# A state-space block and a gated feed-forward block on one core: feed-forward weights turned beside the first tiles, row vectors turned on TensorE, the norms' scalar chain on GpSimd, and other half steps and PSUM banks

### What does this kernel compute?

```python
xz = x @ W_in + b_in; xh, z = split(xz, 2)
xh = silu(conv4_causal(xh) + conv_b)
Bmat = (xh @ W_x + b_x)[..., 16:]
delta = softplus(xh @ W_dt + b_dt)
# for each token: h = exp(delta * A) * h + delta * B * xh; ys = h.sum over the 16 states
y = (ys + xh * D) * silu(z)
x = layernorm(x + y @ W_out + b_out)
h = silu((x @ w1.T) * s1) * ((x @ w2.T) * s2)
h = gelu((h @ h1.T) * sh1); h = gelu((h @ h2.T) * sh2)
x = layernorm(x + (h @ w3.T) * s3)
```

### Which lines change?

1. The block ahead of the tiles is gone. The first period's list begins at once, and each of 44 turns of four 128 x 128 blocks (before: 52 turns of up to four) has a half step and one of the four banks, from age -20 to 52 of the first tile: turned on PE, copied to one of 8 `kept` buffers on ACT, compared on DVE, stored by SP five half steps later. The flag is made at ages 52 to 54, and the engines branch on it after the first period (and not ahead of the first tile). There the feed-forward weights' ring is first filled, after the last stores have landed.
2. Eight row vectors are loaded as 48 contiguous rows, turned by one TensorE transpose and copied to `vec`; `b_in`, `s1` and the others are views of it. The other weights are loaded in the order of their use, each with a semaphore that its first user waits for.
3. In both norms the five small DVE operations (variance plus epsilon, and a Newton step on its inverse root) go: ACT makes 4(v+eps) and its logarithm, GpSimd does six small multiplications and subtractions (`SCALE`, `SCALE2`).
4. Before a scan, DVE now waits for the buffer of `h` between the two scans of a half step for the next half step's, instead of ahead of both.
5. All tables of half steps and `BANK` have other values. DVE's `SCALE` entries (46, 76, `SCALE2` 153) go; GpSimd has them at 53, 77 and 163.
6. Where the rounding would lose something, the matmuls take the weights as plain fp32 in place of a second part. That path is not taken with this input's weights.

```diff
+TURN_AT = ((-20, -19, -19), (-19, -18, -18), (-18, -17, -17), (-17, -16, -16), (-16, -15, -15), (-15, -14, -14),
+           (-14, -13, -13), (-12, -11, -11), (-11, -10, -10), (-9, -8, -8), (-8, -7, -7), (-6, -5, -5), (-5, -4, -4),
+           (-3, -2, -2), (-2, -1, -1), (-1, 0, 0), (0, 1, 1), (1, 2, 2), (4, 5, 5), (5, 6, 6), (7, 8, 8), (8, 9, 9),
+           (10, 11, 11), (11, 12, 12), (13, 14, 14), (15, 16, 16), (17, 18, 18), (19, 20, 20), (21, 22, 22),
+           (23, 24, 24), (25, 26, 26), (31, 32, 32), (32, 33, 33), (38, 39, 39), (39, 40, 40), (40, 41, 41),
+           (41, 42, 42), (42, 43, 43), (43, 44, 44), (44, 45, 45), (45, 46, 46), (47, 48, 48), (49, 50, 50),
...
+TURN_BANK = (2, 1, 0, 2, 1, 0, 3, 0, 3, 2, 3, 2, 3, 1, 3, 2, 1, 0, 0, 3, 0, 3, 0, 3, 2, 3, 2, 0, 2, 0, 3, 2, 3, 3, 0, 2,
+             3, 1, 2, 0, 1, 2, 0, 3)
...
 PE_AT = {
-    ("XT", 0): -35, ("Y01", 0): 22, ("Y23", 0): 36, ("FX", 0): 50, ("DT01", 0): -11, ("DT23", 0): -4,
...
+    ("XT", 0): -32, ("Y01", 0): 30, ("Y23", 0): 36, ("FX", 0): 60, ("DT01", 0): -13, ("DT23", 0): 2, ("OUT", 0): 37,
...
-        weight_loads = [
-            (w_in[:], m_in["W_in"].rearrange("(k p) n -> p k n", p=P)),
-            (w_dt[:], m_in["W_dt"].rearrange("(k p) n -> p k n", p=P)),
-            (w_b[:], m_in["W_x"].rearrange("(k p) n -> p k n", p=P)[:, :, NS:2 * NS]),
...
-            (b_in[:], m_in["b_in"].rearrange("(k p) -> p k", p=P)),
-            (conv_w[:], m_in["conv_w"].rearrange("(k p) o t -> p k (o t)", p=P)),
-            (conv_b[:], m_in["conv_b"].rearrange("(k p) -> p k", p=P)),
-            (b_dt[:], m_in["b_dt"].rearrange("(k p) -> p k", p=P)),
-            (d_skip[:], m_in["D"].rearrange("(k p) -> p k", p=P)),
...
+            sp.dma_start(x_tok[:, 0], x[0, 0:T, :].rearrange("(c p) d -> p c d", p=P)).then_inc(x_loaded[0], 16)
+            for (name, n), lo in zip(ROWS, at):
+                src = (f_in if name in f_in else m_in)[name].rearrange("(k p) -> k p", p=P)
+                sp.dma_start(rows[lo:lo + n, :], src).then_inc(rows_in, 16)
+            sp.dma_start(w_in[:], m_in["W_in"].rearrange("(k p) n -> p k n", p=P)).then_inc(w_in_in, 16)
+            for dst, src in ((conv_w[:], m_in["conv_w"].rearrange("(k p) o t -> p k (o t)", p=P)),
+                             (a_neg[:], m_in["A_log"].rearrange("(k p) n -> p k n", p=P)),
+                             (b_b[:], m_in["b_x"].rearrange("(n o) -> n o", o=1)[NS:2 * NS, :])):
+                sp.dma_start(dst, src, allow_slow_non_contiguous=True).then_inc(small_in, 16)
+            sp.dma_start(w_b[:], m_in["W_x"].rearrange("(k p) n -> p k n", p=P)[:, :, NS:2 * NS]).then_inc(w_dt_in, 16)
+            sp.dma_start(w_dt[:], m_in["W_dt"].rearrange("(k p) n -> p k n", p=P)).then_inc(w_dt_in, 16)
+            sp.dma_start(x_tok[:, 1], x[1, 0:T, :].rearrange("(c p) d -> p c d", p=P)).then_inc(x_loaded[1], 16)
...
+            for i in range(STAGES):
+                load_piece(i)
+            sp.dma_start(w_out[:], m_in["W_out"].rearrange("(k p) n -> p k n", p=P)).then_inc(late_in, 16)
...
+                if not begin:
+                    for p in range(FIRST, 1):
+                        period(p)
...
+            program(0, 0)
+            for t1 in range(TURNS - KEPT, TURNS):
+                sp.wait_ge(kept_stored[t1 % KEPT], stored_count(t1))
+            by_flag(sp, lambda exact: program(exact, 1))
...
+            def scale_rows(tile, made, k, link, mean, ready, count):
+
+
+                pool.wait_ge(made, 3 * k + 3)
+                nc.gpsimd.tensor_tensor(tile[:, 1], tile[:, 2], tile[:, 2], ALU.mult).then_inc(link, 1)
+                pool.wait_ge(link, 5 * k + 1)
+                nc.gpsimd.tensor_tensor(tile[:, 1], tile[:, 1], tile[:, 0], ALU.mult).then_inc(link, 1)
+                pool.wait_ge(link, 5 * k + 2)
+                nc.gpsimd.tensor_tensor(tile[:, 1], three[:, 0:count], tile[:, 1], ALU.subtract).then_inc(link, 1)
+                pool.wait_ge(link, 5 * k + 3)
+                nc.gpsimd.tensor_tensor(tile[:, 3], tile[:, 1], tile[:, 2], ALU.mult).then_inc(link, 1)
+                pool.wait_ge(link, 5 * k + 4)
+                nc.gpsimd.tensor_tensor(tile[:, 4], mean, tile[:, 3], ALU.mult).then_inc(link, 1)
+                pool.wait_ge(link, 5 * k + 5)
...
-                act.wait_ge(var_ready, n + 1)
-                nc.scalar.activation(rs[:, 1], rs[:, 0], ACT.Ln).then_inc(rs_ln, 1)
-                act.wait_ge(rs_ln, 2 * n + 1)
+                act.wait_ge(var_ready, TB * n + TB)
+                nc.scalar.activation(rs[:, 1], mv[:, :, 1], ACT.Ln, bias=eps4[:], scale=4.0).then_inc(rs_ln, 1)
+                nc.scalar.activation(rs[:, 0], mv[:, :, 1], ACT.Identity, bias=eps4[:], scale=4.0).then_inc(rs_ln, 1)
+                act.wait_ge(rs_ln, 3 * n + 2)
...
+            def keep_turn(t):
+                src = wait_full_once(act, t + 1)
+                if t >= KEPT:
+                    act.wait_ge(kept_stored[t % KEPT], stored_count(t - KEPT))
+                nc.scalar.copy(kept[:, t % KEPT, :], src[:]).then_inc(rounded, 1)
...
+            pe.wait_ge(ident_ready, 1)
+            pe.wait_ge(rows_in, 16 * len(ROWS))
+            nc.tensor.transpose(claim_once(0)[:, 0:NROWS], rows[:], ident[0:NROWS, 0:NROWS]
+                                ).then_inc(full[ONCE[0][1]], 1)
+
+            def turn_weights(t):
+                i, k0 = turns[t]
+                pe.wait_ge(staged[i % STAGES], 16 * (i // STAGES + 1))
+                dst = claim_once(t + 1)
+                for j in range(4):
+                    mm = nc.tensor.transpose(dst[:, j * P:(j + 1) * P],
+                                             stage[:, i % STAGES, (k0 + j) * P:(k0 + j + 1) * P], ident[:])
+                mm.then_inc(full[ONCE[t + 1][1]], 1)
...
+            def compare_turn(t):
+                dve.wait_ge(rounded, t + 1)
+                if t >= 2:
+                    dve.wait_ge(freed[ONCE[t - 1][1]], uses_once(t - 1))
+                nc.vector.scalar_tensor_tensor(junk[:, t % 2, :], bank[ONCE[t + 1][1]][:], 0.0,
+                                               kept[:, t % KEPT, :].bitcast(F32), ALU.add, ALU.not_equal,
+                                               accum_out=differ[:, t:t + 1]).then_inc(freed[ONCE[t + 1][1]], 1)
...
-            def scale_rows(e, b):
-                n = 2 * e + b
-                link = (2 * TB + 3) * n + 2 * TB
-                dve.wait_ge(rs_ln, 2 * n + 2)
-                nc.vector.tensor_tensor(rs[:, 1], rs[:, 2], rs[:, 2], ALU.mult).then_inc(norm_link, 1)
-                dve.wait_ge(norm_link, link + 1)
-                nc.vector.scalar_tensor_tensor(rs[:, 1], rs[:, 0], -0.5, rs[:, 1], ALU.mult, ALU.mult
-                                               ).then_inc(norm_link, 1)
-                dve.wait_ge(norm_link, link + 2)
-                nc.vector.scalar_tensor_tensor(rs[:, 3], rs[:, 1], 1.5, rs[:, 2], ALU.add, ALU.mult
-                                               ).then_inc(norm_link, 1)
-                dve.wait_ge(norm_link, link + 3)
-                nc.vector.scalar_tensor_tensor(rs[:, 4], mv[:, :, 0], -1.0, rs[:, 3], ALU.mult, ALU.mult
-                                               ).then_inc(rs_ready, 1)
...
-                        if not second:
-                            wait(dve, h_summed, 2 * (STEPS * n + i + 1 - HS))
-                            wait(dve, saved, STEPS * n + i + 1 - HS)
...
+                            if k == 1:
+
+                                if second:
+                                    wait(dve, h_summed, 2 * (STEPS * n + i + 2 - HS))
+                                else:
+                                    wait(dve, saved, STEPS * n + i + 2 - HS)
```

More of the change, by code:

```diff
@@ L120, with once, is_count @@
 LOOP = (OVER + 1, LAST + 1 + FIRST)
+ONCE = ([(-10 ** 6, TURN_BANK[0])] + [(at[0], b) for at, b in zip(TURN_AT, TURN_BANK)]
+        + [(COUNT_AT[1], COUNT_BANK)])
+KEPT = 8
+def once(p, t, which, lag):
+    return [k for k, at in enumerate(TURN_AT) if isinstance(p, int) and at[which] + lag == PERIOD * p + t]
+def is_count(p, t, which):
+    return isinstance(p, int) and COUNT_AT[which] == PERIOD * p + t
 USES = sorted(BANK, key=lambda key: (PE_AT[key] % PERIOD, list(PE_AT).index(key)))
@@ L135, in uses, with uses_once @@
                 count += here - late
-    return count if known else sum(BANK[k] == BANK[key] for k in USES) * p + count
+    if not known:
+        return sum(BANK[k] == BANK[key] for k in USES) * p + count + sum(b == BANK[key] for _, b in ONCE)
+    return count + sum(b == BANK[key] and at < PERIOD * p + PE_AT[key] % PERIOD for at, b in ONCE)
+def uses_once(k):
+    at, b = ONCE[k]
+    return sum(b == other for _, other in ONCE[:k + 1]) + sum(
+        max(0, min(LAST + 1, (at - PE_AT[key]) // PERIOD + 1)) for key in USES if BANK[key] == b)
 def wait(eng, semaphore, value):
@@ L141, in wait, with for_periods @@
         eng.wait_ge(semaphore, value)
-def for_periods(eng, period):
```

(110 more changed lines are left out.)

473 lines of the change are left out of this document (183 added, 290 removed), and 33 rows, old and new, of tables (BANK, PE_AT, TURN_AT).

### What did one profiled run look like?

The page is one execution under the profiler, slowest core; times in us unless marked ns, Lnnn a source line. Parts: engine busy times, 40 slices in busy tenths (PEclk is TensorE's granted clock), DMA queues, the critical chain, the costliest instruction groups (busy, mean ns, idle before and its releaser), DMA issues.

```text
span 2873.5 us, 49634 instructions
## 1 busy us (share of the span) xinstructions
PE 2563.9 (89%) x13746; PEld 2133.6 (74%) x13746; DVE 2318.4 (81%) x4059; ACT 2224.4 (77%) x4150; POOL 1934.6 (67%) x1894
## 2 busy tenths in 40 slices
PE   4476999999999998999999998999999899998887
PEld 3355887877877777777777787777778777787765
DVE  4499889797887979788796988879798887979631
ACT  3576888988787888878778887888888787898643
POOL 0377677777676777767676776777677677777722
PEclk7688999999999999999999999999999999999998
DMA  9211233333233323323333232233333232333232
GB/s 365 65 38 41 89 117 114 109 110 115 78 103 108 122 97 108 114 82 100 111 108 111 95 111 98 100 104 115 112 101 108 95 100 97 116 117 107 89 115 91
DMA packets 113135, 307.07 MB, mean 107 GB/s; under 512 B 19392, under 2 KB 39104, under 8 KB 112832
## 3 DMA queue, kind: packets, MB, share of 16 engines
q1 hardware_dynamic: 112832, 303.45, 31.3%
HBM read 274.57 MB, written 20.45 MB: 103 GB/s over the span
## 4 chain that ended last, share of the span: by engine, by line
PE 43%; DVE 22%; issue 15%; ACT 13%; POOL 3%; DMA 2%; DVEq 1%; SPq 1%; ACTq 0%; POOLq 0%
PE bank L1054 23%; DVE h L1322 10%; PE ysum L1091 7%; ACT decay L876 4%; PE bank L993 4%; PE bank L973 3%; DVE raw_a L1262 2%; PE bank L1039 2%; POOL drive L678 2%; DVE bank L1177 1%; ACT L730 1%; DVE gate L1256 1%; PE bank L1070 1%; PE bank L1015 1%; PE bank L982 1%
## 5 line engine op out<-in xcount | busy, mean ns | idle before, releaser
L678 POOL TENSOR_TENSOR drive<-b_all,du 128x512 f32<-128x512 f32 x1024 | 1306.2, 1286 | 520.4 <-DVE h L1322 492.7
L1322 DVE TENSOR_TENSOR_SCAN h<-decay,state,drive 128x256 f32<-128x256 f32 x2048 | 1375.4, 731 | 174.9 <-ACT decay L876 86.9
L876 ACT ACTIVATE decay<-delta,a_neg 128x256 f32<-128x256 f32 x2048 | 873.0, 466 | 127.2 <-DVE h L1322 82.1
L1091 PE MATMUL ysum<-ident,h 128*128 128x128 f32 x4096 | 560.4, 277 | 37.8 <-DVE h L1322 30.2
L1091 PEld LDWEIGHTS ysum<-ident,h 128*128 128x128 f32 x4096 | 479.9, 142 | 124.6 <-DVE h L1322 64.5
L1054 PE MATMUL bank<-b_hi,ring 128*128 128x512 f32 x1024 | 426.3, 416 | 7.2 <-POOL b_lo L654 7.2
L1054 PE MATMUL bank<-b_lo,ring 128*128 128x512 f32 x1024 | 412.9, 403 | 0.0
L1054 PE MATMUL bank<-a_hi,ring 128*128 128x512 f32 x1024 | 406.9, 397 | 3.7 <-POOL a_lo L654 1.3
L1054 PE MATMUL bank<-a_lo,ring 128*128 128x512 f32 x1024 | 400.0, 391 | 0.0
L654 POOL TENSOR_TENSOR a_lo<-raw_a,a_hi 128x1024 fp32r<-128x1024 f32 x128 | 304.5, 2380 | 112.1 <-ACT a_hi L850 65.9
L1039 PE MATMUL bank<-fx,ring 128*128 128x512 f32 x1024 | 275.1, 409 | 31.6 <-DVE raw_a L1262 20.5
(11 more groups left out here) (107 smaller groups left out, 3542.0 us busy)
## 6 DMA issues: line engine op xcount, KB each, us to landing
ring<-w_scratch SPq DMA_DIRECT2D x320, 512.0 KB, 3.4
b_all<-b_scratch SPq DMA_DIRECT2D x128, 512.0 KB, 5.1
ring<-w_scratch SPq DMA_DIRECT2D x64, 256.0 KB, 2.7
w_scratch<-kept SPq DMA_DIRECT2D x20, 512.0 KB, 13.2
x_tok<-in_L_attn_x SPq DMA_DIRECT2D x32, 256.0 KB, 3.0
stage<-in_L_ffn_h_w SPq DMA_DIRECT2D x16, 512.0 KB, 9.2
xr_old<-xr_new SPq DMA_DIRECT2D x16, 512.0 KB, 4.4
out<-xr_old SPq DMA_DIRECT2D x32, 256.0 KB, 4.8
```

The costliest lines, as they stand in the source:

```text
L678: nc.gpsimd.tensor_tensor(drive[:, j % PAIRS], b_all[:, st:st + 2, :], du[:, g:g + 1, :].broadcast_to([P, 2, T]), ALU.mult).then_inc(drive ...
L876: nc.scalar.activation(decay[decay_slot(t)][:, k], delta[:, g, :], ACT.Exp, scale=a_neg[:, g, st:st + 1]).then_inc(decay_done, 1)
L1091: mm = nc.tensor.matmul(ysum[:, g % 2, c, :], h[:, i % HS, 2 * second + k, c * P:(c + 1) * P], ident[:], start=first, stop=(i % NQ == NQ - ...
L1322: nc.vector.tensor_tensor_scan(h[:, i % HS, 2 * second + k, :], decay[decay_slot(t)][:, k], drive[:, j % PAIRS, k, :], state[:, b, g, st:s ...
```

### How long did it take before?

| what | value |
|---|---|
| median of 3 runs | 2874.95 us (2873.48 to 2877.99) |
| the profiled execution's own time | 2875.3 us |
| its span in the profile | 2873.5 us |
| granted TensorE clock, mean | 0.962 of full speed |
| PE busy | 2563.9 us (89%), 13746 matmuls |
| DVE busy | 2318.4 us (81%) |
| ACT busy | 2224.4 us (77%) |
| POOL busy | 1934.6 us (67%) |
| chain that ended last, by engine | PE 43%, DVE 22%, issue 15%, ACT 13%, POOL 3% |

### What was predicted before the run?

The prediction took weight preparation to bound the kernel ahead of the tiles, then VectorE and TensorE together. 2875 us less 38 for the start less 40 for the norm chain gave 2797 us, between 2755 and 2840.

### What happened to the run time?

Change in run time: -6.8%.

| | before | after |
|---|---|---|
| median | 2874.28 us (2873.48 to 2877.99) | 2679.56 us (2677.74 to 2681.6) |
| ratio | | 0.932, 95% interval 0.9304 to 0.9337 |
| profiled execution's span | 2873.5 us | 2679.7 us |
| first scan starts at | 115.8 us | 52.0 us |
| first tile's 128 scans | 120.3 us | 138.9 us |

The lower part of the table is read from the start of each 128th scan (two in a half step, 64 half steps in a tile; tiles counted from 0). It adds up to the spans. The start gives 63.8 us and the first tile gives 18.6 us of it back: 45.2 us. Tiles 1 to 14 give 23.9 + 88.5 + 37.0 = 149.4 us, 11.1 us of each tile in the middle. The end gives nothing. The forecast had the start nearly right (38 us) and was far too low for the tiles (40 us).

What follows compares the result with a forecast made beforehand.

Steps and rivals of the forecast that it cites:

- the start: Ahead of the tiles: first scan near 56 us, 60 us earlier; after what is given back, worth about 38 us.
- the tiles: The long middle, 16 tiles: 2.5 us a tile, 40 us, from moving three VectorE norm operations to GpSimd.
- both mechanisms that it named: Removing the wall before the tiles, about 38 us, and moving norm operations from VectorE to GpSimd, 40 us.
- the other half steps and banks: In the tiles: the new order of half steps and banks counted as zero, within 2 us a tile either way.
- the chain: Norms in each tile: three VectorE operations costing 4.4 us a tile go to GpSimd; 2.5 us counted as gain, 40 us.
- the branch: After the first tile: the branch and the one-time store wait cost about 4 us more.
- the 29 comparisons: First tile's half steps, where VectorE is full: some 29 comparisons of about 0.6 us give back about 18 us.
- The rival to the forecast: In each tile: the new order makes TensorE and VectorE wait 5 us more, 80 us, giving 2880 us; slower had chance 0.04.

### Why was the prediction right on the start and wrong in size?

The forecast was 2797 us, from 2755 to 2840; measured were 2679.56 us, 195 us less than before where 78 us had been expected. The direction and both mechanisms that it named were right. It was 117 us short, and that is what three things brought that it had at nothing: the other half steps and banks (45 us), the turns of the loop (55 us) and the moved scan wait (17 us). The rest cancels: 7 us more at the chain, 4 us less at the start, 7 us lost at the end, and 4 us by which the medians of one step differ more than its two spans.

**The start: about right, by two misses that partly offset.** Predicted were 38 us: the first scan 60 us earlier, 18 us given back by the comparisons in the first tile, and 4 us at the branch. The trace has the first scan at 52.0 us in place of 115.8, and the first tile 18.6 us longer (VectorE busy 129.2 us in it, before 112.9): 45.2 us net. But other parts of the change shorten the first tile too. Two kernels that differ in the start alone, both with the new tables and banks, the chain on GpSimd and the old scan wait, have the first scan at 116.6 and 51.7 us, 65 us apart, and a first tile of 113.8 and 144.4 us: 34 us net. The price of the 29 comparisons was too low. The forecast took 0.6 us each from a mean that mixes two shapes, and one took 0.76 us, 22 us in all; and in the second of the two kernels VectorE stood another 8.2 us in the first tile for ScalarE's copies. The branch cost nothing that shows: tile 1 took 144.8 us in both.

**The tiles: the wrong terms.** The step that failed is "The other half steps and banks I count as zero", and with it the step that ended the start's worth with the first tile and so had nothing for the turns of the loop. A tile in the middle takes 11.1 us less, 149.4 us in all over tiles 1 to 14, where the forecast had 2.5 us a tile, 40 us, all of it for the chain. Adding the parts to the kernel before one after another, from 2874 us, shows where the whole gain comes from:

| added | median, us | difference | a tile in the middle |
|---|---|---|---|
| the norms' chain on GpSimd, with room for it | 2827.11 | -47 | 165.2 (-3.2) |
| the new tables of half steps and banks | 2782.26 | -45 | 163.1 (-2.1) |
| the new start, and the program's form with it | 2696.41 | -86 | 158.0 (-5.0) |
| the moved scan wait | 2679.56 | -17 | 157.3 (-0.7) |

The kernels ran on several chips; by their ratios to before on the same chip the steps are 48.6, 40.8, 92.6 and 13.5 us. The order of the additions is one of several, and the parts aren't independent, as the next points show.

**The chain: the right mechanism, priced by three rows, and the condition missed.** The forecast priced 4.4 us a tile from the three costliest of ten groups of small operations and counted 2.5 us of it as gain, 40 us. All ten held VectorE 7.3 us a tile, and with the chain alone moved, and room for it, 3.2 us a tile and 47 us were gained: the sum came out near by luck, since too little was priced and too large a share of it counted. And the same chain at the half steps where VectorE had it cost 19 us in place of gaining 47, since GpSimd comes to a half step before VectorE does and stood 10.2 us a tile for ScalarE's root. The forecast priced the operations and not the place.

**The tables: neither zero nor a term of their own.** With the chain still on VectorE the new tables made the kernel 150 us slower (3024.46 us), and ScalarE then stood 12.5 us a tile for the chain; with it on GpSimd they gained 45 us. They are made for a chain that is ready early. With some room given for it, the chain on VectorE was still 12.9 us a tile slower than on GpSimd in the same order (2921.2 against 2745.44 us), and it held VectorE 12.3 us a tile there. The rival to the forecast, 5 us more in each tile by a worse order, was a real danger in kind, and it is what the tables do without the chain.

**The start's second gain, which wasn't seen at all.** 5.0 us a tile lie in the first four half steps, where the loop over the tiles turns. The two kernels that differ in the start alone differ there, and not in tiles 1 to 3, ahead of the loop's first turn (458.0 and 458.2 us). TensorE stood 6.1 us a turn in the kernel with before's start and 1.7 us in the one with after's, for nothing the profile shows a releaser of; and behind the longer gap the granted clock was 0.60 for 5.8 us (2.3 us on 16 matmuls), behind the shorter it stayed at 1.00. Over the eleven turns that is 55 us. The other parts of this step, 82 us between the two spans, are the 34 us of the start and first tile, and 7 us are lost at the end.

The kernel before has the same step at its turns: TensorE stood 3.6 us in the mean at each of the eleven turns, 40 us in all, and the granted clock was 0.56 in 6 us behind one of them. It was in the trace, as a part of the 15% of "issue" in its chain, which the forecast didn't look into. Against the kernel before itself the turns give less than 5.0 us, 3.0 us a tile: the new tables in the old program had made the first four half steps 2.1 us longer, while the rest of the tile became 4.2 us shorter. So a part of the 55 us only takes back what the tables cost at the turn.

What TensorE stood for is nearly shown. At every turn of every kernel that was traced it goes on 2.2 to 3.2 us after a 16 KB packet of the profile's instruction queue begins, and the packet begins earlier, against the end of TensorE's work, where the standing is short. Why it begins earlier in the new program isn't settled. In both programs TensorE's loop is inside a branch on the flag; the old one has a block of its own ahead, and its copy of the loop for inexact weights has a second part for each feed-forward weight. No run changed one of these alone.

**Outright:** no single part made the 195 us. The largest share is the new start with the program's form: 34 us at the start, and 55 us by shorter turns of the loop, less 7 us at the end. Then come the norms' chain off VectorE (47 us), an order of half steps that is only good with the chain off VectorE (45 us with it, -150 us without), and the scan wait (17 us).

### What carries over to other kernels?

When work moves between engines that run a shared timetable, look at which of them comes to a slot first: the same chain cost 19 us or gained 47 us by a shift of two to five half steps between its links. Price small VectorE operations by the rows, all of them and not the three costliest, and not by their size, above all those that read two tensors in SBUF (the on-chip memory that all engines read) beside a busy GpSimd. And look at the turn of the loop, in "issue" and in the packets of the instruction queue: a gap of 2 us in place of one of 6 us was worth 5 us in each turn here, where TensorE's clock fell behind the longer.

### What did the runs show of the hardware?

**VectorE's small operations end with GpSimd's.** In the kernel before, 58 of the 96 operations of the chain's first two steps that read SBUF alone with two tensors (L1233, L1235, L1298 and L1300) took over 0.3 us, up to 2.4 us, for 2 or 4 elements per partition; worked out from the trace, these ended 15.5 to 19 ns (median of each line) behind the end of a GpSimd tensor operation. L1227, which reads one tensor, took 0.169 to 0.172 us every time. By the page "SBUF — State Buffer" of the Trainium skill, section "Who interferes with whom", a VectorE instruction with two SBUF inputs contends with a GpSimd instruction that reads SBUF, and the pair of ports that the two share is an exclusive lock; this trace agrees, with VectorE's end 15.5 to 19 ns behind GpSimd's. The scans, `delta`, `fx` and the gates, which have an operand in PSUM (the memory that matmuls write to), show no such waits beside the same GpSimd: 2048 scans took 0.721 to 0.753 us.

**The turn of a loop.** In the eleven turns of each kernel TensorE stood 3.1 to 4.0 us a turn in before, 4.9 to 7.4 us with the new tables and the chain on GpSimd in the old program, and 1.3 to 2.6 us in after. All 143 gaps of the eleven traces end 2.2 to 3.2 us (median 2.6) after a packet of 16 KB in the instruction queue begins. The page "Runtime: NRT & Kernel Launch" of the Trainium skill, section "Instruction fetch mechanics", says that a taken branch whose target isn't in the fetched window stalls until it is fetched. The traces agree so far: the gaps are at the loop's eleven turns, and none is at the starts of tiles 1 to 3 and 15, where no turn is taken. What sets when the fetch begins, 0.9 us in the mean after TensorE runs out of work in before and 0.8 us ahead of it in after, no run here shows.

**The clock behind the turn.** In the 6 us behind the turn the granted clock was 0.53 to 0.72 in all eleven turns of before, and 1.00 in nine of eleven of after (0.72 in the other two, behind gaps of 1.7 and 2.0 us).
